# Four-layer adaptive FFN kernel: another order of work in the prologue and the first pair of chunks

## What was changed

It gives each engine's program another order in the prologue and the first pair; the operations, their shapes and their count stay the same, but for the bank of the second weight's last turning. The loads of w1 go behind the mask planes, those of the three broadcast rows (gamma, beta, b1) behind the first Toeplitz tiles, and w3 ahead of Wc1. On TensorE the convolutions of row tiles 0 and 1 go between two parts of the adapters and ahead of the turning of w1, those of tiles 2 and 3 ahead of the products that fold M1, which are put singly between row tiles. The high and low part of Wc go from the first pair into the prologue.

```diff
-        TURNED = (ZB, (U, ZB[2], ZB[3], TB))
+        TURNED = (ZB, (U, ZB[2], ZB[3], U))
...
@@ sync: loads
-            sp.dma_start(w1n, w1.rearrange(kp, p=128)).then_inc(ld["w1"], 16)
             for i in range(2):
                 half = slice(16 * i, 16 * i + 16)
                 sp.dma_start(planes[:, 0, half], masks_p[:, half]).then_inc(sem["masks"][i], 16)
                 sp.dma_start(planes[:, 1, half], masks_n[:, half]).then_inc(sem["masks"][i], 16)
-            for i, dst in enumerate((gam, bet, bb1)):
-                sp.dma_start(dst[:, :], rows[i:i + 1, :].to_broadcast([128, D])).then_inc(ld["rows"], 16)
+            sp.dma_start(w1n, w1.rearrange(kp, p=128)).then_inc(ld["w1"], 16)
...
             load_toeplitz(0, (0, 1), first=True)
+            for i, dst in enumerate((gam, bet, bb1)):
+                sp.dma_start(dst[:, :], rows[i:i + 1, :].to_broadcast([128, D])).then_inc(ld["rows"], 16)
+            sp.dma_start(w3n, w3.rearrange(kp, p=128)).then_inc(ld["w3"], 16)
             sp.dma_start(wcn, Wc1.rearrange(kp, p=128)).then_inc(ld["wcn"], 16)
-            sp.dma_start(w3n, w3.rearrange(kp, p=128)).then_inc(ld["w3"], 16)
             load_toeplitz(0, (2, 3), first=True)
@@ gpsimd
+            norms_of(0)
             pl.wait_ge(ld["rows"], 48)
-
-            norms_of(0)
@@ scalar
             kernels(0)
-            rounded_weight(0)
             act.wait_ge(sem["w2_bits"], 1)
-            for i in range(KD):
+            w2_rows(0), w2_rows(1)
+            rounded_weight(0)
+            w2_rows(2), w2_rows(3)
             for n in range(8, 16):
                 adapters(n)
             integer_weight(0)
-            rounded_weight(1)
-            act.wait_ge(sem["sw_ps"], 1)
-            A(sw1[:, :], U[:, :], Cp).then_inc(sem["sw_row"], 1)
             waves(1, rest)
...
@@ scalar, pair
                 if opening:
-                    split_hi(2), adapter_rows_hi()
+                    adapter_rows_hi()
...
-                c_parts(c, (0, 1))
+                c_parts(c, (0,))
                 if opening:
                     dq1(cn, 1)
-                c_parts(c, (2, 3))
+                c_parts(c, (1, 2, 3))
...
+            t1(0, 0)
+            act.wait_ge(sem["sw_ps"], 1)
+            A(sw1[:, :], U[:, :], Cp).then_inc(sem["sw_row"], 1)
+            rounded_weight(1)
+            dq1(0, 0), t1(0, 1)
+            m1_hi(0)
+            dq1(0, 1)
             integer_weight(1)
-            m1_hi(0)
-            t1(0, 0), t1(0, 1), dq1(0, 0)
-            t1(0, 2), dq1(0, 1)
-            t1(0, 3)
-            dq1(0, 2), gelu(0, 0), dq1(0, 3), gelu(0, 1), t2(0, 0), gelu(0, 2), t2(0, 1)
+            gelu(0, 0), t1(0, 2)
             m1_hi(1)
-            dq2(0, 0), gelu(0, 3), dq2(0, 1), t2(0, 2)
+            dq1(0, 2), gelu(0, 1), t1(0, 3), t2(0, 0), dq1(0, 3), gelu(0, 2), t2(0, 1)
+            m1_hi(2)
+            dq2(0, 0), gelu(0, 3)
+            m1_hi(3)
+            dq2(0, 1), t2(0, 2)
...
-            t2(0, 3)
-            m1_hi(2)
-            dq2(0, 2), kernels(1), dq2(0, 3), kernels(2)
-            m1_hi(3)
-            split_hi(0), split_hi(1)
+            t2(0, 3), dq2(0, 2), kernels(1), dq2(0, 3), kernels(2)
+            split_hi(0), split_hi(1), split_hi(2)
@@ vector
-            weight_scale(1)
-            v.wait_ge(sem["idx_ready"], 1)
...
@@ vector, pair
                 if opening:
-                    w_lo(2), adapter_rows_lo(0, 3)
+                    adapter_rows_lo(0, 6)
...
                 gates(c)
-                if opening:
-                    adapter_rows_lo(3, 5)
...
                 if with_next:
-                    masked(cn, 0)
-                if opening:
-                    w_lo(3)
-                if with_next:
-                    masked(cn, 1)
+                    masked(cn, 0), masked(cn, 1)
                 x2(c)
                 if opening:
-                    adapter_rows_lo(5, HC), w_lo(4)
+                    adapter_rows_lo(6, HC), w_lo(3), w_lo(4)
...
+            masked(0, 0), masked(0, 1)
             v.wait_ge(ld["rows"], 48)
-            masked(0, 0), masked(0, 1)
+            norm(0, 0)
...
+            weight_scale(1)
+            clip1(0, 0), masked(0, 2), norm(0, 1), clip1(0, 1)
             clipped_weight(1)
-            norm(0, 0), masked(0, 2), norm(0, 1), clip1(0, 0), masked(0, 3), norm(0, 2), clip1(0, 1), scaled(0, 0), norm(0, 3)
+            masked(0, 3), scaled(0, 0), norm(0, 2)
             v.wait_ge(sem["q1_tr"], 1)
-            clip1(0, 2), scaled(0, 1)
+            clip1(0, 2), scaled(0, 1), norm(0, 3)
             v.wait_ge(sem["q1_tr"], 2)
-            clip1(0, 3), scaled(0, 2)
+            clip1(0, 3), gelu_max(0, 0), scaled(0, 2)
             m1_low(0)
-            gelu_max(0, 0), scaled(0, 3), gelu_max(0, 1)
+            gelu_max(0, 1)
             v.wait_ge(sem["q1_tr"], NJ)
-            clip2(0, 0)
+            clip2(0, 0), scaled(0, 3)
...
-            m1_low(2)
+            m1_low(3), w_lo(0), w_lo(1)
             kernel_skip(1, rest)
-            m1_low(3), w_lo(0), w_lo(1)
+            w_lo(2)
             finish(0)
@@ tensor
-            for n in range(8, 16):
-                adapters(n)
-            turned_weight(0)
...
+            for n in range(8, 12):
+                adapters(n)
             pe.wait_ge(sem["k_copied"], 1)
             conv(0, 0), conv(0, 1)
+            for n in range(12, 16):
+                adapters(n)
+            turned_weight(0)
             weight_scales()
-            for k in range(2):
-                for m in range(KD):
-                    m1(k, m)
+            conv(0, 2), conv(0, 3)
+            turn1(0, 0)
+            m1(0, 0)
+            g1(0, 0)
+            m1(0, 1), m1(0, 2), m1(0, 3)
+            turn1(0, 1)
+            m1(1, 0)
+            g1(0, 1)
             turned_weight(1)
-            conv(0, 2), conv(0, 3)
-            pe.wait_ge(sem["wq_drained"], 2 * KD)
-            turn1(0, 0), g1(0, 0)
-            turn1(0, 1), g1(0, 1)
-            m1(2, 0)
...
-            m1(2, 3), bw(0), bw(1)
+            m1(2, 3), m1(3, 0)
             turn2(0, 0)
-            bw(2), bw(3)
+            m1(3, 1), m1(3, 2), m1(3, 3)
             turn2(0, 1)
-            m1(3, 0), m1(3, 1)
+            bw(0), bw(1), bw(2), bw(3)
             turn2(0, 2)
             kernels(1)
             turn2(0, 3)
             kernels(2)
-            m1(3, 2), m1(3, 3)
             row_scales(0)
```

More of the change, by code:

```diff
@@ L427, in kernels, with w2_rows @@
                   ).then_inc(sem["k_copied"], 1)
-            kernels(0)
-            rounded_weight(0)
-            act.wait_ge(sem["w2_bits"], 1)
-            for i in range(KD):
+            def w2_rows(i):
                 act.wait_ge(sem["w2_ps"], i + 1)
                 A(W2T[:, i, :], ZB[i][:, :], Cp, scale=rscl).then_inc(sem["w2_ready"], 1)
+            kernels(0)
+            act.wait_ge(sem["w2_bits"], 1)
+            w2_rows(0), w2_rows(1)
+            rounded_weight(0)
+            w2_rows(2), w2_rows(3)
             for n in range(8, 16):
@@ L1081, in w_lo @@
                 STT(split[:, 1], full, SW, split[:, 0], Mu, Su).then_inc(sem["w_lo"], 1)
+            masked(0, 0), masked(0, 1)
             v.wait_ge(ld["rows"], 48)
-            masked(0, 0), masked(0, 1)
+            norm(0, 0)
+            v.wait_ge(sem["idx_ready"], 1)
+            link(TT(gtmp.rearrange("p (g b) -> p g b", b=4), itf[:, I_COND:I_COND + B].rearrange("p (g b) -> p g b", b=4),
+                    bc(cst[:, C_D4:C_D4 + 4], [128, 16, 4], 1), Mu))
+            link(V.tensor_reduce(gsum, gtmp.rearrange("p (g b) -> p g b", b=4), AX.X, A))
+            TS(cidx, gsum, float(T), cst[:, C_C4:C_C4 + 1], Mu, A).then_inc(sem["idx_ready"], 1)
+            weight_scale(1)
+            clip1(0, 0), masked(0, 2), norm(0, 1), clip1(0, 1)
             clipped_weight(1)
-            norm(0, 0), masked(0, 2), norm(0, 1), clip1(0, 0), masked(0, 3), norm(0, 2), clip1(0, 1), scaled(0, 0), norm(0, 3)
+            masked(0, 3), scaled(0, 0), norm(0, 2)
             v.wait_ge(sem["q1_tr"], 1)
-            clip1(0, 2), scaled(0, 1)
+            clip1(0, 2), scaled(0, 1), norm(0, 3)
             v.wait_ge(sem["q1_tr"], 2)
-            clip1(0, 3), scaled(0, 2)
+            clip1(0, 3), gelu_max(0, 0), scaled(0, 2)
             m1_low(0)
-            gelu_max(0, 0), scaled(0, 3), gelu_max(0, 1)
+            gelu_max(0, 1)
             v.wait_ge(sem["q1_tr"], NJ)
-            clip2(0, 0)
+            clip2(0, 0), scaled(0, 3)
             m1_low(1)
@@ L1100, in _ @@
             clip2(0, 2)
+            m1_low(2)
             v.wait_ge(sem["bw_hi"], 1)
@@ L1157, in turned_weight @@
                         pe.wait_ge(sem["wq_drained"], KD)
+                    elif o == 3:
+                        pe.wait_ge(sem["wq_drained"], KD + 1)
                     bank = TURNED[i][o]
@@ L1443, in pair @@
                     pe.wait_ge(sem["x3_sum"], c * KD + KD)
+            for n in range(8, 12):
+                adapters(n)
```

(22 more changed lines are left out.)

## The program it belongs to

```
x = x + L0_ffn(L0_cond(x))   # what the change reorders
x = x + L1_ffn(L1_cond(x))   # M1 = bit planes folded with L1's W; BW likewise with L1's B
x = x + L2_ffn(L2_cond(x))   # Wc, per-sample adapters (AG, BG); Wqk, A2, Wf, Bm
x = x + L3_ffn(L3_cond(x))

L0_cond: y = causal convolution of x with K, K = 2 Re sum_n Ct exp(dtA * l); y += x * D; y *= length mask
L0_ffn:  h = layernorm(y) * gamma + beta
         h = fake_quant(h) @ fake_quant(w1).T + b1      # int8 per row, dynamic scales
         h = gelu(h)
         h = fake_quant(h) @ fake_quant(w3).T + b3
L1_ffn:  W = sum_k 2**bits[k] * (pos_masks[k] - neg_masks[k]) / scale;  y = x @ W.T
x: 64 x 32 x 512, float32
```

## The kernel as it stood

| what | before |
|---|---|
| time, median of 3 runs | 472.31 us (470.35 to 472.56) |
| profiled execution, time | 472.12 us |
| its span | 470.3 us |
| TensorE busy | 422.3 us, 90% |
| VectorE busy | 326.7 us, 69% |
| ScalarE busy | 185.2 us, 39% |
| GpSimd busy | 64.9 us, 14% |

### Profiler output for the unedited kernel

How to read it: one execution, slowest core, us unless ns; L and a number is a source line. 1 busy time by engine, 2 the same in 40 slices (tenths; PEclk the granted TensorE clock), 3 DMA queues, 4 the chain that set the end, 5 groups by cost and what they waited for, 6 DMA issues and landing times.

```text
span 470.3 us, 8312 instructions
## 1 busy us (share of the span) xinstructions
PE 422.3 (90%) x3304; PEld 229.4 (49%) x3304; DVE 326.7 (69%) x738; ACT 185.2 (39%) x297; POOL 64.9 (14%) x76
## 2 busy tenths in 40 slices
PE   0469968789888999999999999999998999999996
PEld 0436423544464553547455445546553555355553
DVE  7895497687998638699767869976778643533332
ACT  3667337463427653024661302456312143311111
POOL 0000158001111300020220002036700000000000
PEclk9997959899999999999999999999999999999999
DMA  7976804362200001230000220001030000012112
GB/s 239 422 237 211 257 18 139 99 220 91 89 3 1 1 1 67 97 106 3 2 0 1 90 89 0 0 0 52 13 115 0 1 1 1 0 56 80 69 68 89
DMA packets 18863, 35.62 MB, mean 76 GB/s; under 512 B 2800, under 2 KB 4880, under 8 KB 18192
## 3 DMA queue, kind: packets, MB, share of 16 engines
q1 hardware_dynamic: 17680, 32.84, 20.1%
q0 software_dynamic: 1152, 2.36, 1.7%
HBM read 30.92 MB, written 4.28 MB: 75 GB/s over the span
## 4 chain that ended last, share of the span: by engine, by line
PE 56%; DVE 30%; ACT 7%; issue 6%; DMA 0%; DVEq 0%
PE out L1145 25%; PE row L1145 9%; PE out L1138 5%; PE row L1253 4%; PE misc L1145 4%; PE row L1138 4%; DVE small L804 2%; DVE mid L856 2%; DVE row_tiles L812 2%; DVE row_tiles L811 2%; DVE row_tiles L797 2%; DVE mid L857 2%; DVE mid L967 2%; DVE mid L920 2%; PE turned L1138 1%
## 5 line engine op out<-in xcount | busy, mean ns | idle before, releaser
L467 ACT ACTIVATE row_tiles<-row_tiles,cst,small 128x512 f32<-128x512 f32 x32 | 25.9, 809 | 53.6 <-DVE small L806 53.6
L1145 PE MATMUL out<-mid,M 128*128 128x512 f16 x192 | 44.3, 380 | 2.7 <-DVE mid L876 2.3
L1145 PE MATMUL row<-row_tiles,X 128*128 128x512 f16 x192 | 44.4, 379 | 1.1 <-DVE X L972 1.1
L1145 PE MATMUL out<-mid,Wc 128*128 128x512 f16 x192 | 43.3, 379 | 2.3 <-DVE mid L920 2.3
L1145 PE MATMUL out<-mid,Wf 128*128 128x512 f16 x192 | 43.7, 379 | 0.0
L1145 PE MATMUL out<-Wqk,mid 128*128 128x512 f16 x192 | 43.1, 379 | 0.2 <-DVE mid L940 0.2
L1253 PE MATMUL row<-toeplitz,x_in_chunk 128*64 128x512 f32 (+3 forms) x256 | 36.8, 440 | 0.0
L1122 DVE SCALAR_TENSOR_TENSOR toeplitz<-row,toeplitz 128x512 f16<-128x512 f32 x16 | 11.1, 692 | 37.0 <-ACT toeplitz L634 37.0
L339 POOL TENSOR_TENSOR small<-small,cst 128x1 f32<-128x1 f32 x16 | 7.2, 452 | 195.4 <-DVE small L801 195.4
L347 POOL TENSOR_TENSOR row_tiles<-row_tiles,b_row 128x512 f32<-128x512 f32 x16 | 21.0, 1318 | 73.0 <-DVE row_tiles L846 72.9
L1145 PEld LDWEIGHTS out<-mid,M 128*128 128x128 f16 x192 | 17.8, 98 | 26.9 <-DVE mid L876 5.7
(11 more groups left out here) (258 smaller groups left out, 787.2 us busy)
## 6 DMA issues: line engine op xcount, KB each, us to landing
toeplitz<-s_kernels SPq DMA_DIRECT2D x16, 512.0 KB, 3.6
x_in_chunk<-xT SPq DMA_DIRECT2D x16, 256.0 KB, 3.5
out<-mid SPq DMA_DIRECT2D x16, 256.0 KB, 2.4
X<-w SPq DMA_DIRECT2D x2, 1024.0 KB, 9.6
mid<-masks_p SPq DMA_DIRECT2D x2, 1024.0 KB, 13.0
mid<-masks_n SPq DMA_DIRECT2D x2, 1024.0 KB, 15.0
Wf<-AsN SPq DMA_DIRECT2D x1, 1024.0 KB, 7.6
X<-Wc SPq DMA_DIRECT2D x1, 1024.0 KB, 8.0
```

The costliest lines, as they stand in the source:

```text
L467: A(YM[:, j, :], YM[:, j, :], Id, bias=magic, scale=scale[:, j:j + 1]).then_inc(done, 1)
L1145: last = P.matmul(o, lhsT(a), rhs(b), start=start and n == 0, stop=stop and n == NP)
```

## On the chip

Slower: a run takes 1.4% more time than it did.

| what | after |
|---|---|
| time, median of 4 runs | 477.51 us (477.20 to 478.19) |
| kernel before beside it, median of 4 runs | 471.33 us (470.09 to 472.56) |
| ratio after to before | 1.0139, 95% interval 1.0111 to 1.0168 |
| profiled execution, time and span | 477.38 us, 475.6 us |
| TensorE busy | 424.0 us, 89% |

The change made the kernel slower by about 6.2 us. The busy times hardly move: the same work was done, with other waits. A turn is the transposing of a tile by matmuls, the integers of a tile are its rounded values, and the row scales are the last step ahead of the first pair's sums. The first fence is the timeline of VectorE in the kernel after; the columns are start, duration, engine, line, operation and tiles, and in brackets the idle time before it and what ended it.

A forecast was written before the change was run, and what follows sets the result against it. Before the first pair no engine is full and VectorE is the longest chain, standing still twice. Sum: 472.3 - 10.4 + 2.3 + 1.2 - 0.6 = 464.8, so about 465.0 us, likely between 460.5 and 470.5.

The forecast's parts named there:

- two idle gaps of VectorE: Before the first pair: VectorE's waits for w3 (4.64 us) and the third convolution (5.74 us) get filled, up to 10.4 us gained.
- the low part of Wc: Prologue: moved ahead of the first pair onto VectorE's chain, it was to cost 2.29 us.
- The later landing of w1: Prologue: w1 loads behind the mask planes, estimated to land 1.2 us later.
- The first pair: First pair: VectorE stays busy with the same work put later, less one adapter row; 0.6 us gained, an estimate.
- TensorE's wait of 1.90 us ahead of Wc's products: First pair: should go, since Wqk's low part of 2.26 us no longer stands ahead of x2.
- The way to no gain: Prologue: ScalarE's strict order stretches bias, gelu and rounding by as much as the gaps gave; about 472.5 us; slower 0.08.

## Review

### Why the prediction was wrong

The kernel became 6.2 us slower, and the forecast was about 7 us faster (465.0 us, counted from 472.3 us). Two placements in the new order made the difference. With both mended the kernel took 464.85 us, 12.7 us less than the changed kernel's 477.51 us; with only Wc's parts back in the first pair it took 473.32 us, and with only TensorE's order mended 469.85 us, beside 470.33 us of the kernel before. So the order on TensorE cost 7.7 to 8.5 us, more than the gain of 5.5 us that the rest of the new order gave, and Wc's place cost 4.2 to 5.0 us on top.

**Main cause, the order on TensorE.** The prediction said that masking and norms of tiles 0 and 1 would fill two idle gaps of VectorE, up to 10.4 us. This is the step that failed. The two gaps, the wait for w3's load and the wait for the third convolution, did close, and the scale of tile 2 was ready 4.6 us sooner than before (60.01 against 64.57 us). But the forecast took VectorE's idle time as time to be gained, without following what its next operations wait for. The new order on TensorE puts the first w1 product, which needs the masking of all four tiles, ahead of the other M1 products of that block, the turn of tile 1 and the turning of w3. TensorE waited 5.90 us there, and with it ScalarE: its M1 copy and its w3 integers need those products and turns, and the rounding of tile 2, which needs none of them, stands behind both in ScalarE's order. So VectorE got a new gap of 8.04 us, and the row scales at the end of the prologue came at 89.95 us, only 0.26 us sooner than before (90.21 us). Moving only these TensorE operations ahead of that product cut the gap to 0.95 us and the time from 477.51 to 469.85 us.

The Trainium skill says of matmuls, in TensorE: Matmul & The Clock Gate, section The mechanism: "strict FIFO, no reordering". The trace agrees: the turn of tile 1 ran at 60.20 us, behind the waiting product, though its input was ready at 52.0 us.

**Second cause, the place of Wc's low part.** The prediction moved the low part of Wc onto VectorE's chain ahead of the first pair and counted 2.29 us for it, VectorE's own time. The direction was right and the term was too small: moved alone into the kernel before it cost 4.65 us, and taken out again it gave 4.2 us in the changed kernel and 5.0 us in the one with TensorE's order mended. VectorE also waits 0.94 to 1.04 us there for the high part on ScalarE, so the first x1 sum, counted from the row scales, came 3.34 us later than before in the kernel with this move alone. TensorE idles 4.09 to 4.39 us before the pair in place of 1.36 to 1.63 us. In every kernel with the longer idle time the pair's first stretch ran at a granted clock of 0.82 to 0.88 and took 13.55 to 14.56 us; in every kernel with the shorter one it ran at 1.00 and took 11.99 or 12.00 us. In its old place the operation held nothing up: VectorE did it at 101.92 us, while TensorE worked on the pair's first products without a break (11.99 of 11.99 us).

The Trainium skill says of this clock, in TensorE: Matmul & The Clock Gate, section What's actually happening: "the default state is throttled, and activity releases the throttle." The trace agrees: after 4.09 us of idle time the granted clock was 0.50 in the first 3.34 us, 0.76 in the next 4 us and then 1.00.

**The later landing of w1.** The prediction put 1.2 us for w1, which now loads behind the mask planes. VectorE's reduction of w1 started at 25.50 us against 24.93 us before, 0.6 us later; over the four executions with this load order it was 0.5 to 2.2 us later. The size was fair.

**The first pair.** The prediction gave it 0.6 us and held the later pairs to be unchanged. From the first convolution of the next chunk to the masking of its third tile the changed kernel did take 0.6 us less than before: a delay of 5.15 us (113.22 against 108.07 us) had become one of 4.56 us (131.85 against 127.29 us). TensorE's wait of 1.90 us ahead of Wc's products went, as forecast; in the kernel with Wc's move alone it stayed, 1.91 us. But by TensorE's last products the delay was 5.24 us again (471.34 against 466.10 us). In all the kernels with the new order that were profiled some 0.5 us was lost, at the masking of the fourth tile in the second and third pairs. So the term was worth about 0.1 us in the end. What loses the rest is not shown.

**The way to no gain.** The prediction named the rounding of tile 2 as the place where the gain could be lost, which is where it was lost, and gave "slower" a chance of 0.08. It blamed ScalarE's own order, gelu of tile 0 being put ahead of that rounding. That order is in the kernel with TensorE's order mended too, and there the wait is 0.95 us, so it is not enough by itself. In the changed kernel the gelu and its table load were 1.9 us (1.28 and 0.63 us) near the end of the 8.04 us; the rest was waiting on TensorE and the steps that followed from it. ScalarE's order still carried the delay to VectorE, and no run changed it. The prediction also named Wc's low part behind its high part; that wait came, about 1 us.

**The sum.** That the forecast of 465.0 us is so near the 464.85 us of the kernel with both placements mended is chance. That kernel has Wc in its old place, so the 2.3 us are not in it, and by the prediction's other two terms its pair should have started 9.2 us sooner (10.4 less 1.2); in its profile it started 6.9 us sooner (89.17 against 96.08 us), where 8.2 us would be left even with w1 as late as it was there (2.2 us). The two gaps were thus worth less than their length even where nothing new was put in their place. The forecast also counted from 472.3 us, where the median over 19 runs of the kernel before is 470.33 us.

### What to carry to other kernels

Idle time of the engine with the longest chain is gained only if all that its next operations wait for is ready earlier too; follow each of them through the in-order engines, and look for an operation with a late input that stands ahead of ones whose inputs are ready. An operation that moves from a place where nothing waits for it to one right ahead of a handover costs its whole duration there, and more if the waiting TensorE falls to its lower clock. Before moving work into a gap, ask which engine pays at the old place and at the new one.

### What the runs showed that was not expected

The price of Wc's low part was about twice its own 2.29 us: about 1 us came from the wait for its high part, and 1.6 to 2.6 us from the lower clock in the stretch behind it, although TensorE's idle time had grown by only 2.5 to 3.0 us. And the same 32 matmuls of the first two convolutions, with the same order ahead of them, took 5.86, 7.35, 7.40 and 6.00 us in the four executions with the new order, at a granted clock of 0.76, 0.61, 0.60 and 0.75. Starts of stages in single profiles can therefore differ by some 2 us between kernels that are alike up to there; the comparison of lengths within one profile, and of medians, held where absolute starts did not. The profile of the kernel before is such a case: it took 472.12 us where its median is 470.33 us, and with the same order on TensorE its row scales came at 90.21 us, in the kernel with Wc's move alone at 88.67 us. Why the clock came out so differently is left open.
